# First attention of a two-layer kernel: another order of the maxima, K, V and context work between the scores groups

### Which function is being tuned?

```python
def _L0_xattn_ref(x, c, Wq, Wk, Wv, Wo):          # x 8x256x128, c 8x1601x128, 16 heads of 64
    q = (x @ Wq).reshape(B, S, H, D).transpose(0, 2, 1, 3)
    k = (c @ Wk).reshape(B, N, D, H).transpose(0, 3, 2, 1)
    v = (c @ Wv).reshape(B, N, D, H).transpose(0, 3, 1, 2)
    mask = jnp.all(c == 0, axis=-1)[:, None, None, :]
    scores = jnp.einsum('bhsd,bhdn->bhsn', q, k) * scale
    scores = jnp.where(mask, -jnp.inf, scores)
    att = jax.nn.softmax(scores, axis=-1)
    out = jnp.einsum('bhsn,bhnd->bhsd', att, v)
    return out.transpose(0, 2, 1, 3).reshape(B, S, H * D) @ Wo
...
x = x + _L0_xattn_ref(_layernorm(x, axis=-1), ctx_1024, ...)    # the change acts here
x = x + _L0_ffn_ref(_layernorm(x, axis=-1), ...)
x = x + _L1_xattn_ref(_layernorm(x, axis=-1), ctx_1024, ...)
x = x + _L1_ffn_ref(_layernorm(x, axis=-1), ...)
```

### What does the change do?

In the list of a step, items now stand in three parts (first, middle, last). The 16 pairs of maxima go one at a time into the places before and behind the middle part of successive steps, from the step after the first K pieces on. The PV pair of a narrow step is an item of the middle part. The K pieces stand in the first three wide steps (2, 3, 3), V in the wide steps from the fourth on and, in even stages, the last step; two V pieces of some stages are made in the stage that uses them, and PV waits for each V piece alone. The context's flags and masks are made one stage earlier than before. The shift, the spread (its transposes) and the reciprocals move by up to one step.

```diff
--- before.py
+++ after.py
@@ -141,12 +141,13 @@
     TURN = 2 * GROUPS
     FIRST_TURN, LAST_TURN = 2, 2 + 3 * TURN
-    SHIFT_STEP, SPREAD_STEP = 10, 11
-    COPY_STEP, NORM_STEP = 1, 9
-    RECIP = (5, 6, 7, 8)
+    COPY_STEP, NORM_STEP = 1, 8
+    RECIP = (4, 5, 6, 7)
     STD_STEP, SCALE_STEP = 4, 8
     EXPERT_SPLITS = [(STAGES - 4, 6), (STAGES - 3, 6)]
-    COST = {"cT": 45, "cxT": 60, "mask": 20, "q": 70, "k": 55, "v": 69}
+    K_AT = [0, 0, 1, 1, 1, 2, 2, 2]
+    V_AT = [(0, 0, 0, 3, 3, 1, 2), (0, 0, 0, 3, 3, 1), (0, 0, 0, 2, 1, 0, 2), (0, 0, 0, 3, 3, 1)]
+    LATE_VS = (0, 0, 2, 2)
     def wide(c, j):
@@ -159,61 +160,66 @@
         if kind == "max":
             return 2
-        return 0 if kind in ("recip", "shift", "flag", "stat", "aggr", "rstd", "scale") else 1
+        return 0 if kind in ("pv", "recip", "shift", "flag", "stat", "aggr", "rstd", "scale") else 1
+
+    def late_vs(s):
+
+        return range(VS - LATE_VS[(s - 1) % GROUPS], VS) if 0 < s < STAGES else range(0)
     def raw_plan(c):
-        rows, others = [[] for _ in range(STEPS)], [[] for _ in range(STEPS)]
+        first, middle, last = [[[] for _ in range(STEPS)] for _ in range(3)]
         wides = [j for j in range(STEPS) if wide(c, j)]
         groups = [j for j in range(STEPS) if not wide(c, j)]
         s = c + 1
+        for j in groups:
+            middle[j].append((c, "pv", 0))
+        vs = [(c, "v", i) for i in late_vs(c)]
         if s < STAGES:
-            seq = [(s, "q", 0)] + [(s, "k", i) for i in range(6)]
-            seq += [(s, "v", 0), (s, "k", 6), (s, "v", 1), (s, "k", 7)]
-            if s % GROUPS == 0:
-                for i in range(4):
-                    rows[0].append((s // GROUPS, "flag", i))
-                seq = [(s // GROUPS, "mask", i) for i in range(4)] + seq
-            contexts = [(c // GROUPS + 1, "cT" if i < 3 else "cxT", i) for i in range(4)] if has_context(c) else []
-            for i in range(2, VS):
-                seq.append((s, "v", i))
-                if contexts:
-                    seq.append(contexts.pop(0))
-            places = wides[:6]
-            total, done = sum(COST[kind] for _, kind, _ in seq), 0
-            k_at = {}
-            for item in seq:
-                j = places[done * len(places) // total]
-                done += COST[item[1]]
-                others[j].append(item)
-                if item[1] == "k":
-                    k_at[item[2]] = j
+            vs += [(s, "v", i) for i in range(VS) if i not in late_vs(s)]
+            middle[wides[0]].append((s, "q", 0))
+            for i, w in enumerate(K_AT):
+                middle[wides[w]].append((s, "k", i))
+            places, taken_up = [(j, part) for j in range(STEPS) for part in (first, last)], 0
             for m in range(MAXES):
-                j = max(k_at[m // 2] + 1, 1 + 10 * m // MAXES)
-                assert j <= SHIFT_STEP
-                rows[j].append((s, "max", m))
-            others[SHIFT_STEP].append((s, "shift", 0))
-            others[SPREAD_STEP].append((s, "spread", 0))
+                taken_up = max(taken_up, 2 * wides[K_AT[m // 2]] + 2)
+                j, part = places[taken_up]
+                part[j].append((s, "max", m))
+                taken_up += 1
+            assert j < wides[5] - 1
+            last[wides[5] - 1].append((s, "shift", 0))
+        if has_context(c):
+            for w, i in ((3, 0), (4, 1), (4, 2), (5, 3)):
+                middle[wides[w]].append((c // GROUPS + 1, "cT" if i < 3 else "cxT", i))
+            for i in range(4):
+                last[11].append((c // GROUPS + 1, "flag", i))
+                middle[wides[6]].append((c // GROUPS + 1, "mask", i))
         if c > 0:
-            others[[j for j in groups if j >= 2][0]].append((c - 1, "den", 0))
+            middle[[j for j in groups if j >= 2][0]].append((c - 1, "den", 0))
             for i, j in enumerate(RECIP):
-                others[j].append((c - 1, "recip", i))
-            others[[j for j in wides if j >= 10][0]].append((c - 1, "proj", 0))
+                last[j].append((c - 1, "recip", i))
+            middle[wides[5]].append((c - 1, "proj", 0))
+        for w, n in enumerate(V_AT[c % GROUPS]):
+            middle[wides[w]] += vs[:n]
+            vs = vs[n:]
+        assert not vs
+        if s < STAGES:
+            middle[wides[5]].append((s, "spread", 0))
         if c == STAGES - 1:
...
-        return [a + b for a, b in zip(rows, others)]
+        return [a + b + c for a, b, c in zip(first, middle, last)]
     def raw_prologue():
@@ -375,6 +381,11 @@
         def made_before(c, kinds):
             return items_of([prologue_items()] if c == 0 else plan(c - 1), c, kinds)
+
+        def v_use(c, i):
+
+            slots = ([prologue_items()] if c == 0 else plan(c - 1)) + plan(c)
+            return [use for slot in slots for s, kind, n, use in slot if (s, kind, n) == (c, "v", i)][0]
         def buffer(c, j):
@@ -654,10 +665,10 @@
             def pv(it, c, j):
                 pe.wait_ge(probs_done, steps_of(it, c, j + 1))
-                if j == 0:
-                    if c > 1:
-                        pe.wait_ge(pv_free, at(it, TURN, c - 1))
-                    all_taken(pe, it, made_before(c, ("v",)))
+                if j % 2 == 0:
+                    taken(pe, it, v_use(c, j // 2))
+                if j == 0 and c > 1:
+                    pe.wait_ge(pv_free, at(it, TURN, c - 1))
                 for p in range(PAIRS):
                     queries = slice(p * S, (p + 1) * S)
                     for odd in range(2):
@@ -676,13 +687,10 @@
                     elif has_next(it, c):
                         scores(it, c + 1, 0)
                     for s, kind, i, use in slot:
-                        if kind == "max":
-                            item(it, s, kind, i, use)
-                    if not wide(c, j):
-                        pv(it, *previous(c, j))
-                        pv(it, c, j)
-                    for s, kind, i, use in slot:
-                        if use is not None and kind != "max":
+                        if kind == "pv":
+                            pv(it, *previous(c, j))
+                            pv(it, c, j)
+                        elif use is not None:
                             item(it, s, kind, i, use)
             pe.wait_ge(consts, 7)
@@ -886,7 +894,7 @@
                     p, piece, half = i // 8, i // 2 % 4, i % 2
                     off, w = PIECES[piece]
                     if i == 0 and s % GROUPS == 0:
-                        slots = [prologue_items()] if it is None and s == 0 else plan(s - 1)
+                        slots = [prologue_items()] if it is None and s == 0 else plan(s - 2)
                         all_taken(dve, it, items_of(slots, s // GROUPS, ("mask",)))
                     for odd in range(2):
                         bank, unit = (use + odd) % BANKS, 2 * PAIRS * half + PAIRS * odd + p
```

More of the change, by code:

```diff
@@ L202, in raw_plan @@
+        assert not vs
+        if s < STAGES:
+            middle[wides[5]].append((s, "spread", 0))
         if c == STAGES - 1:
-            others[0].append((s, "mw", 0))
+            middle[0].append((s, "mw", 0))
             for n in range(7):
-                others[n // 2].append((s, "stat", n))
+                middle[n // 2].append((s, "stat", n))
             for n in range(2):
-                others[4].append((s, "aggr", n))
-            others[5].append((s, "rstd", 0))
+                middle[4].append((s, "aggr", n))
+            middle[5].append((s, "rstd", 0))
@@ L210, in raw_plan @@
             for t in range(14):
-                others[6 + t // 3 if t < 8 else 9 + (t - 8) // 2].append((s, "scale", t))
+                middle[6 + t // 3 if t < 8 else 9 + (t - 8) // 2].append((s, "scale", t))
             for g, j in enumerate((8, 9, 11, 12)):
-                others[j].append((s, "mT", g))
+                middle[j].append((s, "mT", g))
             for g, j in enumerate((9, 10, 12, 12)):
-                others[j].append((s, "ml", g))
-        return [a + b for a, b in zip(rows, others)]
+                middle[j].append((s, "ml", g))
```

### What does the profiler show before the change?

How to read it: one execution, slowest core, us unless ns; L and a number is a source line. 1 busy time by engine, 2 the same in 40 slices (tenths; PEclk the granted TensorE clock), 3 DMA queues, 4 the chain that set the end, 5 groups by cost and what they waited for, 6 DMA issues and landing times. The chain is left out here.

```text
span 2177.4 us, 44623 instructions
## 1 busy us (share of the span) xinstructions
PE 1921.3 (88%) x15941; PEld 1453.9 (67%) x15941; DVE 1336.7 (61%) x3457; ACT 1111.0 (51%) x1588; POOL 1189.8 (55%) x671
## 2 busy tenths in 40 slices
PE   5999999898989999898999999999987799868995
PEld 3766667676667666676767676666765578647774
DVE  6465656665655666556656555655644687767765
ACT  3544445454444444454545454544555689745442
POOL 4655556566556655655656565656675364304440
PEclk8999999999999999999999999999998999969997
DMA  3000000000000000000000000000000121022210
GB/s 87 8 1 16 2 4 2 17 2 4 2 16 4 2 16 2 4 2 17 2 4 2 17 4 2 6 1 6 2 2 20 50 88 58 26 74 61 61 46 23
DMA packets 56431, 41.36 MB, mean 19 GB/s; under 512 B 2516, under 2 KB 53660, under 8 KB 55196
## 3 DMA queue, kind: packets, MB, share of 16 engines
q1 hardware_dynamic: 56220, 38.57, 6.0%
HBM read 37.45 MB, written 1.11 MB: 18 GB/s over the span
## 5 line engine op out<-in xcount | busy, mean ns | idle before, releaser
L521 POOL TENSOR_TENSOR a_den<-a_den,a_probs 128x1024 f32<-128x1024 f32 x352 | 837.9, 2380 | 491.0 <-ACT a_probs L769 490.3
L769 ACT ACTIVATE a_probs<-a_scores,a_mask_col 128x1024 f32<-128x1024 f32 x416 | 463.5, 1114 | 624.6 <-PE a_scores L650 582.0
L895 DVE CUSTOM_DVE_ANT_0 a_work<-a_work,a_mask_row 128x400 f32<-128x400 f32 (+1 forms) x1024 | 558.7, 604 | 226.9 <-PE a_work L561 221.0
L666 PE MATMUL a_pv<-a_probs,a_V 128*64 128x256 f32 x3328 | 424.3, 399 | 0.0
L666 PEld LDWEIGHTS a_pv<-a_probs,a_V 128*64 128x64 f32 x3328 | 228.2, 141 | 139.3 <-issue 45.6
L650 PE MATMUL a_scores<-a_shiftT,a_pick 64*128 64x256 f32 x1664 | 236.4, 279 | 0.0
L646 PE MATMUL a_scores<-a_Q_hi,a_K_hi 64*128 64x256 f32 x832 | 141.5, 335 | 34.1 <-ACT a_probs L769 26.0
L650 PEld LDWEIGHTS a_scores<-a_shiftT,a_pick 64*128 64x128 f32 x1664 | 160.7, 188 | 0.0
L748 ACT ACTIVATE a_V<-a_work 128x512 f32<-128x512 f32 (+1 forms) x224 | 124.5, 567 | 67.7 <-PE a_work L541 63.1
L521 POOL TENSOR_TENSOR a_den<-a_probs 128x1024 f32<-128x1024 f32 x32 | 76.4, 2387 | 149.6 <-ACT a_probs L769 149.6
L539 PE MATMUL a_work<-a_Wv_hi,a_cT_hi 128*128 128x256 f32 x416 | 129.0, 310 | 30.3 <-DVE a_maxes L895 30.2
(11 more groups left out here) (362 smaller groups left out, 4334.2 us busy)
## 6 DMA issues: line engine op xcount, KB each, us to landing
m_gate_rows<-gate_scratch SPq DMA_DIRECT2D x8, 1024.0 KB, 4.7
a_c_nat<-in_ctx_dram SPq DMA_DIRECT2D x8, 768.0 KB
b_c_in<-in_ctx_dram SPq DMA_DIRECT2D x8, 768.0 KB
b_c_nat<-in_ctx_dram SPq DMA_DIRECT2D x8, 768.0 KB
m_w_raw<-in_L_ffn_W_dram SPq DMA_DIRECT2D x16, 256.0 KB, 5.1
a_acc<-in_x_dram SPq DMA_DIRECT2D x8, 128.0 KB, 2.2
out_dram<-tokens SPq DMA_DIRECT2D x4, 256.0 KB, 2.3
tokens<-in_x_dram SPq DMA_DIRECT2D x1, 896.0 KB, 10.2
```

The source lines that it names most:

```text
L521: nc.gpsimd.tensor_tensor(total, so_far, probs[:, buffer(c, j), :], ALU.add).then_inc(den_added, 1)
L666: last = nc.tensor.matmul(PV[HD * odd:HD * odd + HD, c % 2, queries], V[:, c % 2, j, h * HD:(h + 1) * HD], probs[:, buffer(c, j), first:fi ...
L769: nc.scalar.activation(probs[:, buffer(c, j), :].rearrange("p (o n) -> p o n", o=2), Sc[:, :, :], ACT.Exp, bias=mask_col[:, c // GROUPS % ...
L895: nc.vector.tensor_tensor_reduce(out=X[:, bank, :w], in0=X[:, bank, :w], in1=mask_row[:, off:off + w], scale=1.0, scalar=-3e38, op0=ALU.ad ...
```

### How fast was the old version?

| | |
|---|---|
| time, median of 3 runs (lowest to highest) | 2183.98 us (2181.22 to 2190.11) |
| the profiled execution: its own time, its span | 2179.23 us, 2177.4 us |
| busy, share of the span: TensorE, its weight loads | 88%, 67% |
| busy, share of the span: VectorE, ScalarE, GpSimd | 61%, 51%, 55% |
| mean granted clock of TensorE, share of full speed | 0.957 |

### What did the forecast say?

TensorE was taken to bound the first attention, with only its idle time winnable. Gains of 65, 18 and 8 us (91), less 12 us, gave 79 us: 2184 - 79 = 2105 us, between 2080 and 2145.

### What happened to the run time?

The edit saved 4.4% of the run time.

With the change the kernel takes 2087.43 us (median of 4 runs, 2084.41 to 2093.87), against 2184.32 us before: a ratio of 0.9557, 95% interval 0.9527 to 0.9588. The profiled execution has a time of 2089.01 us and a span of 2087.3 us, 90.1 us less than the span before.

What follows compares the result with a forecast made beforehand.

Steps and rivals of the forecast that it cites:

- waits behind maxima: First attention: TensorE's waits for VectorE to free a bank after a maximum, 83 us, of which about 65 would go.
- V work and masks in the last step of even stages: First attention, last step of even stages: this work hides the exponential, saving about 18 of 26 us of waits.
- K splits: First attention: second pair waits for a K split on VectorE, about 0.3 us once or twice a stage, costing 12 us.
- TensorE's work is not changed: First attention: only TensorE's 133 us of idle time can be won; the time cannot fall below about 2051 us.
- the context term: First attention: context one stage ahead and the earlier spread of even stages save about 8 of 14 us of waits.
- The strongest case against: First attention: all 16 pairs wait about 0.4 us, 200 us in place of 133, about 2255 us; slower given 0.03.

### Why was the prediction right, and where it was not?

The change made the kernel faster because pairs of maxima no longer stand directly behind each other on TensorE. VectorE reads a pair out in about 1.07 us, TensorE makes one in 0.35 to 0.45 us, and all of this work shares four banks; with several pairs in a row the next product waits for a bank. With the pairs placed singly these waits fell from 81.0 to 16.0 us. Two runs show that this is the main cause: the changed kernel with the pairs put together again, two in a row, took 2149.2 us, so 62 of the 97 us were lost, and the kernel before with nothing but the single placing took 2072.0 us, 114 us less than the 2186.3 us of before in those runs.

The waits below are those of TensorE from the first to the last copy of PV out of PSUM, which is nearly the whole first attention; that stretch took 1540.2 us before and 1454.5 us after. What is put down to the clock is an estimate: half of the time that TensorE spent at the lower of its two clocks.

- About 65 of the 83 us of waits behind maxima were to go. Right: 65.0 us went (81.0 to 16.0).
- V work and masks in the last step of even stages were to hide the exponential, 18 us. Right: 20.2 us of wait went (24.8 to 4.6), and with that step emptied again the changed kernel took 22.8 us more.
- The context (in the change its masks) one stage ahead and the earlier spread were to save 8 of 14 us. Wrong in sign. The shift's wait did not fall (6.8 to 7.9 us), the context split's rose from 7.4 to 16.0 us, the masks' from 1.1 to 5.2 us. The step missed what VectorE does for the first context piece: it scans the whole context for 1.88 us before it splits the piece and gives the bank back, and the change puts a pair of maxima where it needs that bank, for waits of up to 2.3 us. With the scan moved behind the split, those waits fell to 1.5 us and the time to 2069.8 us.
- K splits were to cost 12 us of new waits. Right in kind, too large: 5.8 us became 11.3 us, so 5.5 us are new.
- TensorE's work is not changed, so only its idle time could be won. This step failed. The waits won come to about 65 us, fewer than the 79 us forecast, yet the stretch is 85.7 us shorter, since TensorE's busy time fell by 20.9 us for the same matmuls. Of that, 11.9 us are the clock: it falls to half of its 2.4 GHz with long or clustered waits, for several us, and there are 14 such falls in the stretch before the change and 8 after it. In the run with the scan moved there is one, 1.7 us in place of 18.8. The other 9 us stay open. They go with the single placing: taken alone it brought the busy time down by 17.4 us beyond the clock's part (the rest of the change gives 8.4 us of that back), and with the pairs put together again the changed kernel's rose by 13.7 us. What in the order of the matmuls does it, no run shows.

So the forecast of 2105 us was 18 us too high, and that it came so near is partly luck, for two errors partly cancel. In the stretch the waits brought 14 us less than forecast, above all by the context term of the wrong sign, and the busy time, taken as fixed, brought 21 us more. That leaves 7 of the 18 us; another 4.4 us were won outside the stretch, and the medians lie 6.8 us further apart than the two profiled spans.

A third error shows only in the runs. The single placing was priced at 65 us, but taken alone it brought 114 us: 71.6 us of waits for maxima and 41.3 us of busy time went. The other parts of the change were counted as a gain of 14 us (26 us of waits less 12), but without them the kernel takes 2072.0 us and with them 2087.4 us, so together they cost 15 us. In the stretch their cost is busy time (20.4 us, of which 12.0 us are the clock by the estimate) and hardly idle time (2.8 us), since the 20.2 us that the exponential no longer holds TensorE nearly pay for the waits that are longer. The filled last step wins 22.8 us and the bank held through the scan gives 17.7 us back. If such terms add, at least 20 us more (15.4 + 22.8 - 17.7) go to the K pieces at the front, the V places and the masks together, for part of the scan's cost is there without the change too; the waits for maxima, K splits and masks are 6.6, 4.9 and 4.1 us longer with them than without them, but no run took those parts one by one, so this share stays an estimate.

The strongest case against, that K splits, reciprocals and maxima crowd VectorE until every pair waits 0.4 us, did not come: TensorE's waits for maxima and K splits together come to 27 us (16.0 + 11.3) for the 480 pairs of the stretch. Its price was slightly mis-added as well: 200 us of waits in place of 133 give 2251 us, not 2255.

### What carries over to other kernels?

Where one engine fills banks in turn and a slower one empties them, spread the filling items singly between work that needs none of those banks, before moving anything else; and on the emptying engine, give the bank back before work that does not need it, since the item that uses that bank next (here four places later) waits for it. Price a cluster of waits at more than its idle time: read the granted clock behind it, for a good part of a gain in "busy" time can come from there (here 11.9 of 20.9 us, by estimate). Try the parts of a change alone: here one part was worth more than the whole.

### What did the runs show of the hardware that was not expected?

Many short waits did not bring TensorE's clock down, a few long or clustered ones did. With the pairs put together again, two in a row, the changed kernel had 120 waits for maxima of at most 0.7 us, and none was followed by a fall of the clock. In the kernel before, 0.85, 0.61 and 0.62 us of wait with a product of 0.45 us between each were followed by several us at 0.50, and in the changed kernel so was a single wait of 2.27 us. But equal waits did not always end alike: of seven waits of 2.3 us for the context split six came with a fall, and of twelve pairs of 0.47 and 1.28 us at the start of a stage before the change only four. The Trainium skill, "TensorE: Matmul & The Clock Gate", section "A second HAM failure mode: psum-queue depth-cycling", tells of a kernel that goes through PSUM banks and idles briefly so often that its clock swings. Frequency alone did not do it here, so for this kernel the measurement decides: the falls came where idle time stood together, though not each time that it did.
